# An audio tower on one core: new stage orders on every engine, keys blocked by 64 rows, rounding on ScalarE, and an earlier plan, pads and expert weights

## The chip, the cores and the metric

The kernel runs on one core of one Trainium2 chip. The metric is the device time of one execution in microseconds (us), lower is better. The core has five engines that run their own instruction queues in order and meet at semaphores: TensorE (PE, with its weight loads PEld), VectorE (DVE), ScalarE (ACT), GpSimd (POOL) and SyncE (SP), which issues transfers.

## What is computed

The reference takes 64 sequences of 125 positions and 192 channels and applies, each with a residual after the first:

```python
h = L0_tok(x)                      # depthwise conv of 7 taps, pointwise, relu, max pool by 2, 2-D DFT (real part), layer norm
h = h + L0_attn(layernorm(h))      # 8 heads, relative positions (Transformer-XL shift), softmax
h = h + L0_ffn(layernorm(h))       # rms norm, int8 activations, ternary weights: bitlinear, silu(gate) * up, bitlinear
h = h + L1_attn(layernorm(h))      # 12 query heads on 3 key heads, rotary, softmax
h = h + L1_ffn(layernorm(h))       # router over 8 experts, the best one: silu(x w1) * (x w2) @ w3, times its probability
```

## The kernel before

**Two loops.** The tile loop takes 32 tiles of two sequences (62 positions each after pooling, in 64 lanes). The expert loop then takes tiles of 128 tokens that share an expert.

**The tile loop** is cut into some 95 stages, named by layer: `t_` (token layer), `a_` (first attention), `f_` (quantised feed-forward), `b_` (second attention), `r_` (router). Each engine has a list of `(lag, stage)` pairs, written by hand, and `overlapped` runs it: in round n a stage of lag k works on tile n - k. So one round holds five tiles at different layers, an engine does its stages in the order of its list, and a stage that waits holds up all that stand behind it on its engine. Rounds at either end, where some tiles don't exist, are unrolled; the rest is a hardware loop.

**Stages that the text speaks of.**

- PE: `a_project` makes queries and keys into banks a0 and a2. It waits until ScalarE has copied both parts of the previous tile's transposed heads (`a_copy_heads_lo`, `a_copy_heads_hi`), because these lie in the banks that it and its neighbours write. `a_relative` multiplies queries with relative keys, `a_output` is the output projection, `f_transpose_y` and `f_down` end the feed-forward, `b_output` ends the second attention, `f_transpose_x` starts the feed-forward.
- ScalarE: `a_expo` and `b_expo` are the softmax exponentials (8 and 12 activations), `t_middle_tap` the convolution's middle tap, `a_copy_x`, `t_copy_x`, `b_copy_o` and others copy PSUM banks to SBUF, `normalise` applies a layer norm.
- DVE: `t_convolve_1` and `_2` (the other six taps), `a_residual`, `f_residual`, `b_residual` (each with the moments of the next norm), `b_rotate`, `b_key_blocks` (the keys copied into 8 and 4 masked blocks), `quantise` (scale, then rounding by adding and subtracting a large constant).
- POOL: inverse square roots and shifts of the norms, in tiny operations, and the scatter of each tile's rows to the experts' regions in DRAM (`r_scatter`).
- SP: loads the next `x_tok`, and writes the relative scores to DRAM and reads them back shifted (`a_skew`).

**Between the loops** the last scatter must land; then DVE makes the plan (how many tiles each expert has, where they start) in some 40 tiny steps, SP writes padding rows behind each expert's rows and waits for them, and POOL loads w1 and w2 of all experts in four groups. w3 (3 MB) was loaded by SP at the very start.

The wait that matters most below, in `a_project` and unchanged by the diff:

```python
pe.wait_ge(a_xTr, m + 1)
after_previous(pe, a_or, 2 * m)      # both copies of tile m - 1
```

Of the kernel before, what the change touches and what calls it, by code (L numbers as in the profile page):

```python
# [86 lines left out]
def audio_tower(nc, x, taps, w_pw, b_pw, dft, dft_seq, gamma, beta,  # L87
                wq0, wk0, wv0, wo0, bo0, rk_feat, wrk, bias_q, w_in, g_in, w_out, g_out,
                wqkv1, wo1, rope, blocks, ident_in, router_w, router_b, w1, w2, w3, tri, real, prefer, region, steps, tokens, out):
# [5 lines left out]
    with ctx:  # L95
# [21 lines left out]


# [3 lines left out]
        c_dft = lp("c_dft", [P, KT, 2 * D])  # L122
# [8 lines left out]
        pooled = lp("pooled", [P, KT, 2, T])  # L131
        hT = lp("hT", [P, KT, 2, TP])
# [9 lines left out]
        c_bias_q = lp("c_bias_q", [P, 2, HP])  # L142
        rk = lp("rk", [P, HP, REL])
# [9 lines left out]
        rel_tok = lp("rel_tok", [P, 2, REL, HP])  # L153
        rel_skew = lp("rel_skew", [P, 2, T, HP])
# [29 lines left out]
        c_blocks = lp("c_blocks", [P, 2 * REP])  # L184
# [8 lines left out]
        kBD_lo = lp("kBD_lo", [P, 2 * REP, P])  # L193
# [28 lines left out]
        ssq = {k: lp(f"ssq_{k}", [P, 1]) for k in ("x", "y")}  # L222
        amax = {k: lp(f"amax_{k}", [P, 1]) for k in ("x", "y")}
# [10 lines left out]
        def bank(name):  # L234
# [70 lines left out]
        WEIGHT_GROUPS, GE = 4, NE // 4  # L305
        w_group = sem("weights_group")
# [27 lines left out]
        def weights_of(w, e):  # L334
            return w[:, bass.ds(e, 1), :].rearrange("p a n -> p (a n)")

        block = ctx.enter_context(nc.Block())
        LOADS_T, LOADS_A, LOADS_F, LOADS_B = 9 * 16, 8 * 16, 5 * 16, 11 * 16
# [19 lines left out]
        def _(sp):  # L358
# [33 lines left out]
            sp.dma_start(w3_sb[:, :, :, :], w3.rearrange("e (k p) d -> p e k d", p=P)).then_inc(w_e, 16)  # L392
# [6 lines left out]
            sp.dma_start(c_tokens[:, :], tokens).then_inc(w_b, 16)  # L399

# [4 lines left out]
            def a_skew(m):  # L405

                written = 16 * m + 16 if isinstance(m, int) else sp.snap(16 * m + 16)
                used = m if isinstance(m, int) else sp.snap(m)
                after_previous(sp, a_rel, 32 * m)
                sp.wait_ge(a_rs, 2 * m + 2)  # L410
                sp.dma_start(rel_dram, rel_tok[:, :, :, :].rearrange("p a r h -> p (a r h)")).then_inc(a_wr, 16)
                sp.wait_ge(a_wr, written)
                if not first(m):
                    sp.wait_ge(a_shift, used)
                for b in range(2):
                    sp.dma_start(
                        rel_skew[TP * b:TP * b + TP, :, :, :].rearrange("p a s h -> p a (s h)"),
                        bass.AP(rel_dram.tensor, b * TP * 2 * RW + (T - 1) * HP,
                                [[2 * RW - HP, TP], [RW, 2], [1, T * HP]])).then_inc(a_rel, 16)
# [3 lines left out]

            sp.wait_ge(r_scattered, 16 * TILES)
            sp.wait_ge(planned, 1)
            sp.wait_ge(pads_ready, 1)
            for e in range(NE):
                at = sp.value_load(plan[0:1, PAD_ROW + e:PAD_ROW + e + 1], min_val=0, max_val=NE * CAP)
                sp.dma_start(routed[bass.ds(at, P), :], pad_rows[:, :]).then_inc(pads_written, 16)
            sp.wait_ge(pads_written, 16 * NE)  # L430
# [21 lines left out]
        def _(pool):  # L452
            for dst, value in ((half[:, :], -0.5), (c_eps[:, 0:1], EPS), (c_eps[:, 1:2], EPS_RMS), (c_eps[:, 2:3], 1.0 / D),
                               (c_eps[:, 3:4], 1.0 / HID0), (c_eps[:, 4:5], -1.0)):
                pool.memset(dst, value).then_inc(half_set, 1)
            pool.wait_ge(half_set, 6)
# [37 lines left out]
            def scale_and_shift(k):  # L494

                def stage(m):
# [4 lines left out]
                    pool.wait_ge(var_eps[k], 2 * m + 2)  # L501
                    pool.tensor_tensor(out=rstd[k][:, :], in0=var[k][:, :], in1=half[:, :],  # L502
                                       op=ALU.pow).then_inc(rstd_ready[k], 1)
                    pool.wait_ge(rstd_ready[k], m + 1)
# [3 lines left out]
            t_scale, a_scale, f_scale, b_scale = (scale_and_shift(k) for k in ("t2", "a", "f", "b"))  # L508

# [8 lines left out]
            def r_scatter(m):  # L518
                pool.wait_ge(r_slot, m + 1)
                pool.wait_ge(r_row, m + 1)  # L520
                pool.wait_ge(b_kept, m + 1)

# [4 lines left out]
                (2, a_keep), (5, b_scale), (3, f_inv_sqrt_y), (1, t_inv_sqrt), (1, t_scale), (5, r_scatter),  # L527
                (3, f_scale), (2, a_scale), (2, f_inv_sqrt_x)))

            pool.wait_ge(r_scattered, 16 * TILES)  # L530
            for g in range(WEIGHT_GROUPS):
                es = slice(g * GE, (g + 1) * GE)
                for w, src, r in ((w1_sb, w1, slice(0, KB)), (w2_sb, w2, slice(KB, P))):
                    pool.dma_start(w[:, es, :], src[es, 0:P, :].rearrange("e p n -> p e n")).then_inc(w_group, 16)
                    pool.dma_start(w12_hi[r, es, :], src[es, P:D, :].rearrange("e p n -> p e n")).then_inc(w_group, 16)
                pool.wait_ge(w_group, 64 * (g + 1))
                for e in range(GE):
                    pool.tensor_tensor(out=w_spare[:, g * GE + e:g * GE + e + 1], in0=half[:, :], in1=half[:, :],
                                       op=ALU.add).then_inc(w_ready, 1)
# [14 lines left out]
        def _(pe):  # L554
# [32 lines left out]
            def t_pointwise(m):  # L587
                pe.wait_ge(t_conv, m + 1)
                for lo, hi, at in ((0, P, 0), (P, D, 2 * PAIRS)):
                    dst = pt[0:hi - lo, at:at + 2 * PAIRS]  # L590
                    mm(dst, c_wpw[:, 0, lo:hi], conv_lo[:, :, :].rearrange("p b s -> p (b s)"), stop=False)
                    mm(dst[:, 0:PAIRS], c_wpw[:, 1, lo:hi], conv_hi[:, :], start=False, stop=False)
                    last = mm(dst[:, PAIRS:2 * PAIRS], c_wpw[:, 2, lo:hi], conv_hi[:, :], start=False)
                last.then_inc(t_pw, 1)

            def t_dft(m):
                pe.wait_ge(t_h, m + 1)
                for kt in range(KT):
                    last = mm(pt[:, 0:2 * D], hT[:, kt, :, :].rearrange("p b s -> p (b s)"), c_dft[:, kt, :],
                              start=kt == 0, stop=kt == KT - 1)  # L600
                last.then_inc(t_z, 1)
# [16 lines left out]
            def a_project(m):  # L618
# [5 lines left out]
                for hp in range(HP):  # L624
                    for w, dst, r, sig in ((c_wq0, pa0, slice(0, KB), a_q), (c_wk0, pa2, slice(KB, P), a_k)):
                        last = mm(dst[:, hp * P:(hp + 1) * P], w[r, 1, hp * P:(hp + 1) * P], a_xT[r, 1, :],
                                  start=False, stop=hp == HP - 1)
                        if hp == HP - 1:
                            last.then_inc(sig, 1)

            def a_relative(m):
                pe.wait_ge(a_kr, m + 1)
                pe.wait_ge(a_qrr, m + 1)
                pe.wait_ge(a_qwr, m + 1)
                for hp in range(HP):
                    for h2, (dst, sig) in enumerate(((pa0, a_r1), (pa2, a_r2))):
                        r = slice(h2 * TP, (h2 + 1) * TP)
                        last = mm(dst[:, 0:RW].rearrange("p (r h) -> p r h", h=HP)[:, :, hp], qr[r, hp, :], rk[r, hp, :])
                        if hp == HP - 1:
                            last.then_inc(sig, 1)  # L640

            def a_project_v(m):
                pe.wait_ge(a_rs, 2 * m + 2)
                banks = ((pa0, a_v1), (pa2, a_v2))
                for b, (dst, sig) in enumerate(banks):
                    for h2 in range(2):
                        mm(dst[h2 * TP:(h2 + 1) * TP, 0:HP * DV], a_xT[:, 0, b * TP:(b + 1) * TP], c_wv0[:, 0, h2, :], stop=False)
                for b, (dst, sig) in enumerate(banks):
                    r = slice(b * KB, (b + 1) * KB)
                    for h2 in range(2):  # L650
                        mm(dst[h2 * TP:(h2 + 1) * TP, 0:HP * DV], a_xT[r, 1, b * TP:(b + 1) * TP], c_wv0[r, 1, h2, :],
                           start=False).then_inc(sig, 1)
# [103 lines left out]
            def b_scores(m):  # L756
                pe.wait_ge(b_qTr, m + 1)
                pe.wait_ge(b_kBDr, m + 1)
                for b in range(2):
                    rows = slice(b * TP, (b + 1) * TP)  # L760
                    for dst, kt, kbd, n in ((pb0, 0, kBD_lo, 2 * REP), (pb1, 1, kBD_hi, REP)):
                        last = mm(dst[rows, 0:n * T].rearrange("p (h s) -> p h s", h=n), qT1[:, kt, rows],
                                  kbd[:, :, b * TP:b * TP + T])
# [765 lines left out]
```

## Time and profile before

| | |
|---|---|
| median of 3 runs | 1322.16 us (1320.11 to 1323.41) |
| profiled execution, its own time | 1322.74 us |
| its span, first to last instruction | 1320.9 us |
| mean granted TensorE clock | 0.921 of full speed |
| tile loop with its ends | about 0 to 1084 us |
| gap until the first expert tile | about 1084 to 1119 us |
| expert loop | about 1119 to 1321 us |

The profile is one execution. Its engine rows give start and length of groups of instructions in us from the span's start; a bracket tells how long the engine had been idle and what ended that. The time outside the span (1.8 us) is launch and end.

### The profile page before, as it was taken

What the parts mean: (1) busy time and instruction counts of PE and PEld (TensorE: products, weight loads), DVE (VectorE), ACT (ScalarE), POOL (GpSimd) and SP (SyncE); (2) the same over time, 40 slices, a digit from 0 to 9 for tenths busy, and PEclk for the clock granted to TensorE, in tenths of its full rate; (3) what the DMA queues carried; (4) which work ended last, traced back from release to release, by engine and by line L of the source; (5) the groups of instructions that cost most, each with busy time, mean ns of one, the idle gap of its engine ahead of it and who ended that gap; (6) DMA issues with size and microseconds to landing.
All of it is one profiled execution on the core that took longest, in us unless ns stands there. A gap on an engine that the chain in (4) does not pass through costs nothing.

```text
span 1320.9 us, 30155 instructions
## 1 busy us (share of the span) xinstructions
PE 1055.9 (80%) x9022; PEld 815.8 (62%) x9055; DVE 935.2 (71%) x2986; ACT 729.0 (55%) x2417; POOL 357.7 (27%) x980
## 2 busy tenths in 40 slices
PE   2578888888888888888888888888886530888885
PEld 1456666666666666666666666666664320777774
DVE  2268888887888888888888788888886531455553
ACT  1436767666666666666666666666665310333331
POOL 2012233322223332323332222233332112122221
PEclk9979999999999999999999999999999655999999
DMA  8100111111111111111111111111110017111111
GB/s 286 36 30 30 30 42 35 44 41 44 39 35 35 35 35 35 35 41 35 35 38 47 43 40 35 35 35 35 35 36 30 7 49 208 45 53 52 51 54 37
DMA packets 47102, 64.03 MB, mean 48 GB/s; under 512 B 6557, under 2 KB 38080, under 8 KB 46944
## 3 DMA queue, kind: packets, MB, share of 16 engines
q1 hardware_dynamic: 41600, 47.99, 11.7%
q0 software_dynamic: 5472, 15.67, 3.8%
q8 instruction: 15, 0.25, 0.1%
q14 instruction: 15, 0.12, 0.0%
HBM read 36.57 MB, written 27.37 MB: 48 GB/s over the span
## 4 chain that ended last, share of the span: by engine, by line
issue 48%; DVE 17%; POOL 15%; PE 7%; ACT 4%; DMA 4%; SPq 2%; POOLq 1%; DVEq 0%; ACTq 0%
PE bank_a L556 3%; DMA w_hi<-in_w 2%; PE bank_b L556 1%; DVE f_gate L1216 1%; DVE conv_hi L1124 1%; DVE amax_y L1217 1%; POOL rstd_f L502 1%; DVE o L1198 1%; POOL rstd_b L502 1%; POOL rstd_t L475 1%; POOL rstd_a L502 1%; POOL rstd_y L486 1%; POOL hold_a L515 1%; DVE conv_lo L1120 1%; DVE res_b L1258 1%
## 5 line engine op out<-in xcount | busy, mean ns | idle before, releaser
L1120 DVE SCALAR_TENSOR_TENSOR conv_lo<-xT_lo,c_taps,conv_lo 128x248 f32<-128x248 f32 x192 | 90.1, 470 | 33.2 <-ACT conv_hi L890 23.6
L480 POOL TENSOR_TENSOR var_y<-ssq_y,c_eps 128x1 f32<-128x1 f32 x32 | 6.1, 190 | 344.8 <-ACT f_sq L987 344.8
L1399 DVE COPY w_now<-w_sb 128x512 f32 x34 | 14.5, 427 | 106.1 <-PE bank_a L556 103.1
L556 PE MATMUL bank_a<-e_xT,w_now 128*128 128x128 f32 x544 | 70.2, 283 | 23.8 <-DVE e_gate L1404 22.9
L556 PEld LDWEIGHTS bank_a<-e_xT,w_now 128*128 128x128 f32 x544 | 64.7, 195 | 33.0 <-DVE w_now L1400 29.2
L965 ACT ACTIVATE b_in<-res_b,norm_shift_f,rstd_f 128x192 f32<-128x192 f32 x32 | 17.5, 546 | 120.0 <-POOL norm_shift_f L505 120.0
L1016 ACT ACTIVATE p<-bank_b,max 128x62 f32<-128x62 f32 x384 | 80.6, 336 | 5.4 <-DVE max L1295 5.4
L556 PE MATMUL bank_a<-c_wv,a_xT 64*64 64x384 f32 (+1 forms) x512 | 80.2, 506 | 0.1
L1065 ACT ACTIVATE e_tanh<-bank_a 128x512 f32<-128x512 f32 x34 | 20.3, 597 | 108.7 <-PE bank_a L556 108.7
L556 PE MATMUL bank_a<-a_xT,c_wq 64*128 64x128 f32 (+1 forms) x512 | 74.8, 288 | 1.7 <-ACT a_xT L856 1.6
L556 PE MATMUL bank_a<-c_wo,oT 128*128 128x192 f32 x384 | 74.6, 347 | 1.9 <-ACT oT L856 1.9
L1286 DVE TENSOR_TENSOR kBD_lo<-bank_b,c_blocks 128x1024 f32<-128x1024 f32 x32 | 39.2, 1225 | 49.9 <-PE bank_b L559 49.9
L939 ACT ACTIVATE p<-s,max 128x62 f32<-128x62 f32 x256 | 64.1, 334 | 13.4 <-DVE max L1187 13.4
L556 PE MATMUL bank_a<-rk,qr 64*128 64x123 f32 x512 | 53.6, 373 | 22.1 <-ACT kBD L856 18.0
L556 PE MATMUL bank_a<-a_xT,c_wk 64*128 64x128 f32 (+1 forms) x512 | 69.2, 281 | 0.0
L556 PEld LDWEIGHTS bank_a<-a_xT,c_wq 64*128 64x128 f32 (+1 forms) x512 | 62.6, 191 | 10.7 <-ACT a_xT L856 2.8
L556 PEld LDWEIGHTS bank_a<-c_wo,oT 128*128 128x128 f32 x384 | 64.8, 198 | 3.9 <-ACT oT L856 2.6
L1124 DVE SCALAR_TENSOR_TENSOR conv_hi<-xT_hi,c_taps,conv_hi 128x124 f32<-128x124 f32 x192 | 65.8, 343 | 0.0
L556 PE MATMUL bank_b<-c_wqkv,b_xT 128*128 128x288 f32 x128 | 64.1, 650 | 1.3 <-ACT b_xT L856 1.3
L556 PEld LDWEIGHTS bank_a<-rk,qr 64*128 64x128 f32 x512 | 45.3, 261 | 30.4 <-ACT kBD L856 30.4
L556 PEld LDWEIGHTS bank_a<-a_xT,c_wk 64*128 64x128 f32 (+1 forms) x512 | 62.6, 191 | 0.0
L856 ACT ACTIVATE f_xqT<-bank_f 128x128 bf16<-128x128 bf16 x64 | 13.8, 268 | 87.3 <-PE bank_f L559 87.3
(259 smaller groups left out, 3128.5 us busy)
## 6 DMA issues: line engine op xcount, KB each, us to landing
rel_scores<-rel_tok SPq DMA_DIRECT2D x32, 492.0 KB, 2.6
rel_skew<-rel_scores SPq DMA_DIRECT2D x64, 124.0 KB, 2.8
x_tok<-in_x SPq DMA_DIRECT2D x32, 187.5 KB
w_sb<-in_w POOLq DMA_DIRECT2D x8, 512.0 KB, 6.0
e_rest<-routed SPq DMA_DIRECT2D x34, 97.0 KB
e_tok<-routed SPq DMA_DIRECT2D x34, 96.0 KB, 1.9
w_sb<-in_w SPq DMA_DIRECT2D x1, 3072.0 KB, 19.2
w_hi<-in_w POOLq DMA_DIRECT2D x8, 256.0 KB, 6.3
```

What stands on the lines that cost most here:

```text
L475: pool.tensor_tensor(out=rstd[k][:, :], in0=var[k][:, :], in1=half[:, :], op=ALU.pow).then_inc(rstd_ready[k], 1)
L502: pool.tensor_tensor(out=rstd[k][:, :], in0=var[k][:, :], in1=half[:, :], op=ALU.pow).then_inc(rstd_ready[k], 1)
L556: return nc.tensor.matmul(dst, lhsT, rhs, start=start, stop=stop)
L856: return nc.scalar.activation(dst, src, ACT.Copy)
L939: last = nc.scalar.activation(p0[:, h, 0:T], s0[:, h, :], ACT.Exp, bias=max0[:, h:h + 1])
L965: nc.scalar.activation(dst, src, ACT.Identity, scale=rstd[k][:, :], bias=shift[k][:, :]).then_inc(done, 1)
L1016: last = nc.scalar.activation(p1[:, h, 0:T], src[:, at * T:(at + 1) * T], ACT.Exp, bias=max1[:, h:h + 1])
L1065: nc.scalar.activation(e_tanh[:, :], pa0[:, :], ACT.Tanh, scale=0.5).then_inc(e_tanhr, 1)
L1120: c.mark(v.scalar_tensor_tensor(conv_lo[:, :, :], xT_lo[:, :, k:k + PAIRS], c_taps[:, 0, k:k + 1], conv_lo[:, :, :], ALU.mult, ALU.add))
L1124: ins = v.scalar_tensor_tensor(conv_hi[:, :], xT_hi[:, k:k + PAIRS], c_taps[:, 1, k:k + 1], conv_hi[:, :], ALU.mult, ALU.add)
L1286: v.tensor_tensor(kBD_lo[:, :, :], pb1[:, 0:P].unsqueeze(1).broadcast_to([P, 2 * REP, P]), c_blocks[:, :].unsqueeze(2).broadcast_to([P, 2 ...
L1399: v.tensor_copy(w1_now[:, :], weights_of(w1_sb, e)).then_inc(e_lo_set, 1)
```

## The change

It has these parts.

1. **Orders.** The lists of PE, ScalarE, DVE and POOL are new. Some stages move across the round's seam: `a_transpose` from lag 2 to 1, `b_probs_transpose` and `b_values` from 5 to 4, `f_silu` and `f_quantise_y` from 3 to 4, `a_normalise` from 2 to 3, `b_normalise` from 4 to 5, `r_scatter` from 5 to 6.
2. **Rounding.** DVE only finds the scale; ScalarE rounds in two activations (times scale plus the constant, then minus the constant), and POOL makes the dequantising factors.
3. **Blocks by 64 rows.** Keys of the second attention go into 4 masked blocks for each half of 64 partitions, and scores, the high channels of the pointwise product and of the DFT are multiplied with 64 rows or columns at a time. Pooling and relu of the high channels use all 128 partitions.
4. **Queries.** DVE makes `qr` alone; ScalarE makes `qw` from it with four activations.
5. **Relative scores** lie head by head: PE writes them contiguously, DVE reads them contiguously, and the shifted read from DRAM has rows of 62 numbers (248 bytes) where it had 248 numbers (992 bytes).
6. **Plan and pads.** The plan takes 13 larger steps and doesn't wait for the last scatter. The pads (twice the rows) are written before the last tile's scatter, which waits for them.
7. **Weights.** w3, w1 and w2 of four experts are loaded on ScalarE's queue in the tile loop (`t_copy_z`, tile 2); the other four experts on POOL's after it.

```diff
+        lp("early_weights", [P, EARLY, 3, HID1])
...
             def t_copy_z(m):
-                act.wait_ge(t_z, m + 1)
+                if isinstance(m, int) and m == 2:
+                    act.dma_start(w3_sb[:, :, :, :], w3.rearrange("e (k p) d -> p e k d", p=P)).then_inc(w_e, 16)
+                    load_weights(act, slice(0, EARLY), w_early)
+                act.wait_ge(t_z, 2 * m + 2)
...
+            sp.wait_ge(pads_placed, 1)
+            sp.wait_ge(r_scattered, 16 * (TILES - 1))
+            for e in range(NE):
+                at = sp.value_load(pads_at[0:1, e:e + 1], min_val=0, max_val=NE * CAP)
+                sp.dma_start(routed[bass.ds(at, 2 * P), :].rearrange("(a p) w -> p a w", p=P),
+                             pad_rows[:, :].unsqueeze(1).broadcast_to([P, 2, ROW])).then_inc(pads_written, 16)
             sp.wait_ge(r_scattered, 16 * TILES)
...
+            def f_round(k, work, dst, done):
+                def stage(m):
+                    act.wait_ge(qsc_ready[k], m + 1)
+                    nc.scalar.activation(work, work, ACT.Identity, scale=qsc[k][:, 0:1], bias=magic[:, 0:1]).then_inc(rounded_of[k], 1)
+                    act.wait_ge(rounded_of[k], m + 1)
...
+                    nc.scalar.activation(dst, work, ACT.Identity, bias=magic[:, 1:2]).then_inc(done, 1)
...
             overlapped(pe, (
-                (1, t_transpose), (5, b_probs_transpose), (3, a_transpose_heads), (5, b_values), (3, a_output),
-                (5, b_transpose_o), (4, f_transpose_y), (2, a_transpose), (5, b_output), (4, f_down), (2, a_project),
...
+                (1, t_transpose), (3, a_transpose_heads), (5, b_transpose_o), (2, a_project), (4, f_transpose_y),
+                (5, b_output), (4, f_down), (3, a_output), (2, a_relative), (4, b_transpose), (1, t_pointwise),
+                (4, b_project), (2, a_scores), (2, a_project_v), (4, b_transpose_qk), (1, t_dft), (5, r_transpose),
+                (3, f_transpose_x), (4, b_scores), (1, t_dft_seq), (5, r_route), (2, a_probs_transpose),
+                (3, f_project_up), (3, f_project_gate), (5, r_rank), (4, b_probs_transpose), (2, a_values),
+                (4, b_values), (1, a_transpose)))
...
             overlapped(act, (
-                (1, t_copy_x), (5, b_copy_probs), (3, a_copy_heads_hi), (3, a_copy_heads_lo), (1, t_middle_tap),
...
+                (3, a_copy_probs), (5, b_copy_probs), (2, a_normalise_in), (4, f_square_y), (2, a_copy_x),
+                (1, t_copy_x), (3, a_copy_heads_hi), (1, t_middle_tap), (5, b_copy_o), (4, f_round_y),
+                (3, a_copy_heads_lo), (4, f_copy_y), (2, a_copy_k), (2, a_bias_qw), (4, b_normalise_in),
+                (2, a_copy_rel_odd), (2, a_copy_rel_even), (4, b_copy_x), (3, f_normalise_in), (3, f_square_x),
+                (4, b_copy_v), (1, t_relu), (5, r_normalise_in), (2, a_copy_v1), (2, a_copy_v0), (3, f_round_x),
+                (4, b_copy_q), (5, r_keep), (5, r_copy_x), (3, f_copy_x), (1, t_copy_z), (2, a_expo), (4, b_expo),
+                (5, r_expo), (3, f_tanh_gate)))
...
             overlapped(dve, (
...
+                (4, f_silu), (3, a_normalise), (5, b_normalise), (4, f_quantise_y), (1, t_convolve_1), (2, a_bias_q),
+                (5, b_residual), (4, f_residual), (1, t_convolve_2), (3, a_residual), (1, t_pool), (4, b_rotate),
+                (3, f_quantise_x), (4, b_key_blocks), (2, a_max_scores), (4, b_max_scores), (1, t_moments),
+                (5, r_choose), (5, r_choose_one), (1, t_norm), (5, r_slots)))
```

## Rows read from the trace of the kernel before

**Rows 1.** The page: busy us of the engines, share of the span, instructions

```profile
PE 1055.9 (80%) x9022; PEld 815.8 (62%) x9055; DVE 935.2 (71%) x2986; ACT 729.0 (55%) x2417; POOL 357.7 (27%) x980
```

**Rows 2.** Timeline of PE: `a_project` in two pairs of rounds (start, length)

```profile
193.99 1.15 PE L556 MATMUL bank_a<-a_xT,c_wq 128*128 128x128 f32 x8
...
223.37 1.15 PE L556 MATMUL bank_a<-a_xT,c_wq 128*128 128x128 f32 x8
...
499.78 1.15 PE L556 MATMUL bank_a<-a_xT,c_wq 128*128 128x128 f32 x8
...
502.64 0.27 PE L556 MATMUL bank_a<-a_xT,c_wk 64*128 64x128 f32 x1
...
530.49 1.15 PE L556 MATMUL bank_a<-a_xT,c_wq 128*128 128x128 f32 x8
```

**Rows 3.** One microsecond: busy PE, PEld, DVE, ACT, POOL, granted clock, DMA

```profile
507.00:508.00 1.00, 1.00 (x3) 0.78 (x3) 0.34 (x1) 0.86 (x2) 0.93 (x2) 0.50 0.00 0
```

**Rows 4.** Timeline of ScalarE, one round

```profile
516.17 0.69 ACT L983 ACTIVATE f_tanh<-bank_f,dequant_x 128x512 f32<-128x512 f32 x1
...
517.52 2.00 ACT L939 ACTIVATE p<-s,max 128x62 f32<-128x62 f32 x8 [0.28 <-DVE max L1187]
...
527.49 0.55 ACT L965 ACTIVATE a_in<-res_a,norm_shift_t,rstd_t 128x192 f32<-128x192 f32 x1
```

**Rows 5.** Timeline of DVE, one round

```profile
500.15 0.34 DVE L1315 TENSOR_TENSOR res_m<-res_b,bank_b 128x192 f32<-128x192 f32 x1
...
503.14 0.69 DVE L1176 SCALAR_TENSOR_TENSOR qr<-bank_a,c_bias_q 128x512 f32<-128x512 f32 x1
...
504.35 0.47 DVE L1120 SCALAR_TENSOR_TENSOR conv_lo<-xT_lo,c_taps,conv_lo 128x248 f32<-128x248 f32 x1
...
506.03 0.34 DVE L1124 SCALAR_TENSOR_TENSOR conv_hi<-xT_hi,c_taps,conv_hi 128x124 f32<-128x124 f32 x1
...
507.66 0.74 DVE L1216 SCALAR_TENSOR_TENSOR f_x<-f_in,rstd_x,c_gin 128x192 f32<-128x192 f32 x1 [1.29 <-POOL rstd_x L486]
...
509.08 0.14 DVE L1221 TENSOR_TENSOR dequant_x<-quant_unit_x,wsc 128x1 f32<-128x1 f32 x1
...
510.02 0.41 DVE L1274 TENSOR_TENSOR rot_c<-bank_b,c_rope 128x240 f32<-128x240 f32 x1
...
511.38 0.41 DVE L1141 TENSOR_REDUCE pooled<-bank_t 128x124 f32<-128x248 f32 x1
```

**Rows 6.** Timeline: POOL's norm factors, the norm behind them, ScalarE's copies

```profile
502.21 0.18 POOL L498 TENSOR_TENSOR var_f<-meanvar_f,c_eps 128x1 f32<-128x1 f32 x1 [2.57 <-DVE meanvar_f L1107]
...
503.48 0.55 ACT L965 ACTIVATE b_in<-res_b,norm_shift_f,rstd_f 128x192 f32<-128x192 f32 x1 [3.84 <-POOL norm_shift_f L505]
...
509.12 0.86 ACT L856 ACTIVATE vBD<-bank_b 64x48 f32<-64x48 f32 x4 [0.94 <-PE bank_b L556]
```

**Rows 7.** Timeline at the start: SP's issues behind w3, and PE

```profile
17.35 11.83 SPq L393 DMA_DIRECT2D c_tri<-in_tri  x1
...
36.14 1.10 PE L559 MATMUL bank_t<-ident,x_tok 125*128 125x125 f32 x4 [7.64 <-DMA x_tok<-in_x]
```

**Rows 8.** Timeline between the loops

```profile
1070.25 1.04 POOL L524 DMA_INDIRECT routed<-moe_row,slot_now  x1 [0.49 <-issue]
...
1079.99 0.15 DVE L1355 RECIPROCAL moe_row<-exp_sum 128x1 f32<-128x1 f32 x1
...
1083.76 0.17 DVE L1370 TENSOR_TENSOR tiles_of<-filled,c_region 128x8 f32<-128x8 f32 x1 [3.62 <-DMA routed<-moe_row,slot_now]
...
1095.01 8.66 SPq L429 DMA_DIRECT2D routed<-pad_rows  x8
...
1118.83 0.69 PE L559 MATMUL bank_t<-ident,e_tok 128*128 128x128 f32 x2 [39.62 <-DMA e_tok<-routed]
```

**Rows 9.** Transfers: issues, KB each, median us from issue to landing

```profile
rel_skew<-rel_scores SPq DMA_DIRECT2D x64, 124.0 KB, 2.8
...
routed<-pad_rows SPq DMA_DIRECT2D x8, 193.0 KB, 6.0
```

More of the change, by code:

```diff
@@ L526, in _ @@
             overlapped(pool, (
-                (2, a_keep), (5, b_scale), (3, f_inv_sqrt_y), (1, t_inv_sqrt), (1, t_scale), (5, r_scatter),
-                (3, f_scale), (2, a_scale), (2, f_inv_sqrt_x)))
+                (4, f_dequant_y), (6, r_scatter), (4, f_scale), (3, a_scale), (5, b_scale), (3, f_inv_sqrt_x),
+                (3, f_dequant_x), (2, a_keep), (1, t_inv_sqrt), (1, t_scale), (3, f_inv_sqrt_y)))
             pool.wait_ge(r_scattered, 16 * TILES)
[L531 to L539, printed above, removed]
+            for e, landed in w_late.items():
+                load_weights(pool, slice(e, e + GE), landed)
+            for landed, es in ((w_early, range(EARLY)), *((landed, range(e, e + GE)) for e, landed in w_late.items())):
+                pool.wait_ge(landed, 64)
+                for e in es:
+                    pool.tensor_tensor(out=w_spare[:, e:e + 1], in0=half[:, :], in1=half[:, :], op=ALU.add).then_inc(w_ready, 1)
             out_rows = out.rearrange("b t c -> (b t) c")
@@ L910, in a_copy_x, with a_bias_qw @@
                 copy(a_xT[KB:P, 1, :], pa0[0:KB, P:2 * P]).then_inc(a_xTr, 1)
+            def a_bias_qw(m):
+                act.wait_ge(a_qrr, m + 1)
+                after_previous(act, a_s, 2 * m)
+                for hp in range(HP):
+                    last = nc.scalar.activation(qw[:, hp, :], qr[:, hp, :], ACT.Identity, bias=bias_step[:, hp:hp + 1])
+                last.then_inc(a_qwr, 1)
             def a_copy_k(m):
-                act.wait_ge(a_k, m + 1)
+                act.wait_ge(a_qk, 2 * m + 2)
                 after_previous(act, a_s, 2 * m)
@@ L1043, in _ @@
             overlapped(act, (
-                (1, t_copy_x), (5, b_copy_probs), (3, a_copy_heads_hi), (3, a_copy_heads_lo), (1, t_middle_tap),
-                (2, a_normalise_in), (5, b_copy_o), (4, f_copy_y), (2, a_copy_x), (4, b_normalise_in), (2, a_copy_k),
-                (3, f_normalise_in), (4, b_copy_x), (3, f_square_x), (2, a_copy_rel_odd), (2, a_copy_rel_even),
-                (4, b_copy_v), (5, r_normalise_in), (3, f_copy_x), (1, t_relu), (2, a_copy_v0), (4, b_copy_q),
-                (5, r_copy_x), (3, f_tanh_gate), (2, a_copy_v1), (2, a_expo), (1, t_copy_z), (3, f_square_y),
-                (2, a_copy_probs), (4, b_expo), (5, r_expo), (5, r_keep)))
+                (3, a_copy_probs), (5, b_copy_probs), (2, a_normalise_in), (4, f_square_y), (2, a_copy_x),
[5 more added lines that the diff above has]
+                (5, r_expo), (3, f_tanh_gate)))
             def e_copy_x(j):
```

321 lines of the change are left out of this document (172 added, 149 removed).

## The prediction

> **What bounds the kernel now.** I read the page first, then the timeline of each engine over one round of the tile loop, the granted clock over the same round, and the timelines of the start and of the gap between the loops. The page shows no engine at its limit: PE is busy for 80%, DVE 71%, ScalarE 55% [rows 1]. So the loop is read round by round. `a_project` starts at 193.99 and 223.37, a round of 29.38 us; later it starts at 499.78 and 530.49, a round of 30.71 [rows 2]. What differs is the clock: in the later rounds there is a stretch at 0.50 of full speed, which is 1.2 instead of 2.4 GHz [rows 3]; it comes behind PE's waits for the second attention's norm. So a round costs 29.38 by its own order and 1.33 by the clock. ScalarE works without a gap from 517.52 to 527.49 and then waits: its next norm comes after an idle 3.84 us [rows 4, 6]. DVE is nearly always at work, with a wait of 1.29 for an inverse square root [rows 5]. Ahead of the loop PE waits 7.64 us for the second tile's `x`, because SP's issue of a tiny table stood 11.83 us behind w3 [rows 7]. Between the loops, the last slots are ready at 1079.99 and the first expert transpose starts at 1118.83 [rows 8]: 38.8 us.
>
> **The tile loop: a round laid out by hand.** The work that leaves DVE (rounding, `qw`, half the key blocks) goes mostly to ScalarE. Since engines run in order, I follow the new lists instead of adding up busy time. Two pieces follow each other in a ring.
>
> *First, from `a_expo` to `a_copy_heads_lo`, all on ScalarE.* The stretch of 9.97 us [rows 4] holds `a_expo`, `t_copy_z`, `f_square_y`, `a_copy_probs`, `b_expo`, `r_expo`, `r_keep`, `t_copy_x`, `b_copy_probs`, both head copies and `t_middle_tap`. In the new list the first piece is the same without `t_copy_z` and `r_keep` (0.6 together), and with `f_tanh_gate` (0.6, being pipelined), `a_normalise_in` (0.55), `a_copy_x` (0.65, from four similar copies in 0.86 [rows 6]), `b_copy_o` (0.4) and `f_round_y`. Rounding is new: two activations of 512 columns, each between the 0.55 of 192 columns and somewhat over the 0.69 of `f_tanh`, which also has 512 [rows 4]; I take 0.69 twice, 1.4, with bounds of 1.1 and 1.6. That is 9.97 - 0.6 + 0.6 + 0.55 + 0.65 + 0.4 + 1.4 = 13.0, and 0.4 of handovers: 13.4 us.
>
> The Trainium skill (ScalarE: Activation LUTs, What ACT_TABLE_LOAD costs) prices an activation at 186 ns, 0.833 ns a column and 93 ns for each operand read from a column of SBUF; for `f_tanh` that is 0.71, and the trace agrees with 0.69. By it the first rounding, with two such operands, would be an estimated 0.80, 0.11 a round more, and the sum below 1372.
>
> `a_project` must wait for this whole piece: it needs both head copies, the second now stands behind `f_round_y`, and `f_round_y` behind DVE's scale, which in turn needs the silu. PE has only transposes and small products meanwhile and runs dry for some 4 us ahead of `a_project`. Behind the waiting `a_project` on PE stand `f_transpose_y`, `b_output`, `f_down` and `a_output`, and DVE's three residuals wait for those.
>
> *Second, from `a_project` back to `a_expo`.* `a_project` 3.0 (499.78 to 502.91 with its tail [rows 2]); `f_transpose_y` and `b_output` 0.9 at the same rate; DVE's `b_residual`, `f_residual` and `a_residual` 2.99 (500.15 to 503.14) with `t_convolve_2` between them, 2.02 (504.35 to 506.37) [rows 5]; POOL's factors 1.3 (502.21 to 503.48 [rows 6]); `f_normalise_in` and its square 1.0; `b_copy_v` 0.9 [rows 6]; `b_rotate` 1.4 (510.02 to 511.38); the scale of x 1.45 (507.66 to 509.08) [rows 5]; `f_round_x` twice 0.55, the 192-column norm [rows 4]; then `b_copy_q`, `r_keep`, `r_copy_x`, `f_copy_x` and `t_copy_z` in front of `a_expo`, five of about 0.4, 2.0. That makes 18.0, and 0.6 of handovers: 18.6.
>
> So a round is 13.4 + 18.6 = 32.0 us at full clock. The idle piece ahead of `a_project` is longer than the waits after which the clock falls today, and `a_project` and what follows lie on the ring, so I add the same 1.33: 33.3. Against 30.71 that is 2.6 more in some 25 full rounds (the first ones, with missing layers, I leave as they are): **+65 us**. Bounds: 32.0 without a clock loss (+32), and 34.5 with twice that loss (+95).
>
> **What is hidden.** Blocking by 64 rows changes PE's scores, pointwise product and DFT by between -1.0 and +1.0 us a round, as the halves run side by side or not; none stands on the ring, the work beside it being `b_copy_v` and `b_rotate`; if that cover goes, up to 1 us a round, +25. Fewer key columns, `qr` alone, and contiguous relative scores relieve DVE and PE where they wait anyway: 0. `qw` costs ScalarE four activations of about 0.25 while it waits for POOL: 0. POOL's dequantising factors, some 0.2 each, lie beside the same waits: 0.
>
> **The start.** Without w3, SP issues the second `x` some 12 us earlier, and PE's 7.64 is free. But PE now has `a_transpose` of tile 0, with the relative keys and the weight sums, ahead of the second `t_transpose`. I take **-6**, bounds -8 and 0.
>
> **Weights on ScalarE's queue.** Five large issues go out in an early round. SP's row shows what the next issue does behind w3: 11.83 us [rows 7], with other loads in front of it. ScalarE stands still meanwhile, and `a_expo` behind it. Some is covered by DVE's weight rounding in that round. I take **+8**, bounds 0 and +15.
>
> **Between the loops.** The pads start when the next to last scatter has landed, about 1073 (issued at 1070.25), so 7 us ahead of the last slots. Eight issues take 8.66 and a landing 6.0 [rows 8, 9]: 7.7 after the slots. The last scatter waits for that, then takes the 3.8 of 1079.99 to 1083.76; the plan is done beside it. SP's table loads and the first rows' transfer take about 6.5 (each pad step of 1.08 has one such load). So the first transpose is at 18 instead of 38.8, with the first four experts' weights there: **-21**, bounds -15 and -25, by pads that land in 12 us or in about 3.
>
> **Sum**, against the profiled execution's own 1322.7, which is within 0.1% of the median: 1322.7 - 6 + 8 - 21 + 65 = **1369 us**.
>
> **Rivals.**
>
> *The loop gets no slower.* If ScalarE reaches `a_copy_heads_lo` while PE is still at its own work, `a_project` waits for nothing, and the relief of DVE (nearly full today) and of PE counts. For it speaks that each of the three engines then has only some 25 us of work a round. Against it, the ring above is made of stages that each wait for the one before. Rounds of 29.4 to 30.7 would give 1304 - 33 to 1304, I take 1292. It decides at (1322.7 - 1303.7) / 25 = 0.76 over 30.71: a round of 31.5.
>
> *The clock doesn't fall.* Rounds of 32.0 give 1303.7 + 32 = 1336. For it: the first rounds of today keep the full clock. Against: longer idle.
>
> *Short rows.* The shifted read of the relative scores has rows of 248 bytes; now the 992-byte rows land 2.8 us after the issue [rows 9]. By the layout they would land about 1 us ahead of need. Landing twice as late, they would put `a_expo` 1.3 us later: +33, 1402. The Trainium skill (DMA: Bandwidth & Descriptors, Specifications) asks for 512 bytes or more for full rate, which speaks for it; no run here shows such rows yet.
>
> *No net change*: a round of about 31.5, as priced.
>
> **Chances.** Forecast (1350 to 1400) 0.50; clock doesn't fall (1327 to 1350) 0.16; short rows or worse 0.04: slower 0.70. The loop no slower: faster 0.25. No change 0.05; a difference of 0.3% is about what a measurement of this kernel can tell. The predicted time is the likeliest case's. The range leaves out half of the faster cases' lower end and what lies above the short rows: 1292 to 1402; the forecast's own is 1350 to 1400.
>
> **What would show it.** In the profile after: `a_project` starts 32 to 34.5 us apart, PE idle some 4 us ahead of it with ScalarE's copy of the heads as releaser, `a_copy_heads_lo` right behind two roundings of 0.7; a stretch of 0.50 clock in most rounds from `a_project` on; ScalarE still for 5 to 15 us once, at its weight issues; 15 to 20 us from the last slots to the first expert transpose. I am wrong if rounds are under 31.5, if PE's wait ahead of `a_project` is short, or if PE rather than ScalarE ends the ring.

## The result, and the profile after

The changed kernel takes 1399.93 us (median of 10, 1396.03 to 1404.56) against 1322.79 us (10 runs beside it): a ratio of 1.058, interval 1.0546 to 1.0612. That is 77 us slower. The forecast was 1369, with a range of 1350 to 1400: the direction is right, and the time lies on the upper edge of the range (five of the ten runs are above 1400).

First the page, with the rows of `a_project` and of the relative scores. Compare the engines with [rows 1]: VectorE gave up 117 us of work, ScalarE took up 117, and PE grew by 18.

```profile
PE 1073.4 (77%) x9278; PEld 820.1 (59%) x9311; DVE 818.6 (59%) x2672; ACT 845.9 (61%) x2673; POOL 370.2 (26%) x1099
...
L588 PE MATMUL bank_a<-a_xT,c_wq 64*128 64x128 f32 (+1 forms) x512 | 118.0, 401 | 128.0 <-ACT oT L892 128.0
...
rel_skew<-rel_scores SPq DMA_DIRECT2D x64, 124.0 KB, 3.0
```

The second line is `a_project`: PE stood 128.0 us ahead of it, all of it for ScalarE's copy of the heads (`oT`). That wait occurs 31 times, so 4.1 us a round. One round in PE's timeline:

```profile
614.49 0.38 PE L591 MATMUL bank_b<-ident,o 128*128 128x128 f32 x2
619.04 2.07 PE L588 MATMUL bank_a<-a_xT,c_wq 128*128 128x128 f32 x8 [4.17 <-ACT oT L892]
...
624.39 0.40 PE L591 MATMUL bank_f<-ident,f_yq 128*128 128x128 bf16 x4
```

PE is done with its small transposes at 614.87, waits 4.17 us, and then needs 2.07 us for the eight products that took 1.15 [rows 2]. The whole of `a_project` takes 5.35 us, to the start of the next stage at 624.39. On ScalarE, the piece of the round that ends there:

```profile
605.30 2.00 ACT L984 ACTIVATE p<-s,max 128x62 f32<-128x62 f32 x8
...
616.93 0.81 ACT L1025 ACTIVATE f_gate<-f_gate,magic,qscale_y 128x512 f32<-128x512 f32 x1
617.78 0.72 ACT L1031 ACTIVATE f_yq<-f_gate,magic 128x512 bf16<-128x512 f32 x1
618.41 0.58 ACT L892 ACTIVATE oT<-bank_a 128x512 f32<-128x512 f32 x1
624.83 0.60 ACT L892 ACTIVATE f_yqT<-bank_f 128x512 bf16<-128x512 bf16 x1 [5.84 <-PE bank_f L591]
```

From `a_expo` at 605.30 to the end of `a_copy_heads_lo` at 618.99 ScalarE works with one gap of 0.39. The two roundings, 0.81 and 0.72, stand right ahead of the copy for which PE waits, and then ScalarE itself waits 5.84 us for PE. The Trainium skill (ScalarE: Activation LUTs, What ACT_TABLE_LOAD costs) would make these two an estimated 0.80 and 0.71, and the trace agrees.

The clock in the same round (one microsecond a row: busy PE, PEld, DVE, ACT, POOL, granted clock):

```profile
617.00:618.00 1.00, 0.00 (x0) 0.00 (x0) 1.00 (x5) 0.97 (x2) 0.83 (x3) 0.56 0.00 0
620.00:621.00 1.00, 1.00 (x7) 1.00 (x6) 0.00 (x0) 0.00 (x0) 0.00 (x0) 0.50 0.00 0
624.00:625.00 1.00, 1.00 (x14) 0.88 (x13) 0.46 (x1) 0.17 (x1) 0.00 (x0) 1.00 0.00 0
```

It goes down to 0.50 (1.2 GHz) while PE stands still, stays there through nearly all of `a_project`, and is back when that ends. Before, the stretch at 0.50 lay behind PE's waits for the second attention's norm [rows 3]. VectorE's `qr` marks the rounds:

```profile
590.42 0.69 DVE L1237 SCALAR_TENSOR_TENSOR qr<-bank_a,c_bias_q 128x512 f32<-128x512 f32 x1 [5.95 <-PE bank_a L588]
...
624.54 0.69 DVE L1237 SCALAR_TENSOR_TENSOR qr<-bank_a,c_bias_q 128x512 f32<-128x512 f32 x1 [5.96 <-PE bank_a L588]
```

A round is 34.12 us where it was 30.71, and VectorE, which was busy for 25.8 of the 30.7 us before, now waits 5.96 us in one place. The issues of the weights on ScalarE's queue, in the third round:

```profile
82.13 0.55 ACT L1025 ACTIVATE f_x<-f_x,magic,qscale_x 128x192 f32<-128x192 f32 x1 [4.65 <-DVE qscale_x L1281]
...
83.87 0.44 ACTq L937 DMA_DIRECT2D w_sb<-in_w  x1
...
84.35 7.21 ACTq L349 DMA_DIRECT2D w_sb<-in_w  x1
91.59 1.20 ACTq L350 DMA_DIRECT2D w_sb<-in_w  x1
92.82 0.61 ACTq L349 DMA_DIRECT2D w_sb<-in_w  x1
93.47 1.12 ACTq L350 DMA_DIRECT2D w_sb<-in_w  x1
94.63 0.49 ACT L892 ACTIVATE z_sb<-bank_t 128x384 f32<-128x384 f32 x1 [10.34 <-issue]
```

ScalarE stands 10.34 us; 7.21 of it is the issue right behind w3. Between the loops:

```profile
1181.48 9.36 SPq L444 DMA_DIRECT2D routed<-pad_rows  x8
...
1192.19 0.15 DVE L1412 RECIPROCAL moe_row<-exp_sum 128x1 f32<-128x1 f32 x1
...
1193.89 0.42 POOL L558 TENSOR_TENSOR pool_spare<-half 128x1 f32<-128x1 f32 x1 [7.81 <-DMA routed<-pad_rows]
...
1199.98 9.84 SPq L456 DMA_DIRECT2D e_tok<-routed  x2
...
1208.59 0.69 PE L591 MATMUL bank_t<-ident,e_tok 128*128 128x128 f32 x2 [17.17 <-DMA e_tok<-routed]
```

From the last slots to the first expert transpose it is 16.4 us, where it was 38.8 [rows 8]. The balance, from the starts of `qr` of tiles 0, 1, 2 and 31, the last slots, the first expert transpose and the end of the span:

| stretch | before | after | difference |
|---|---|---|---|
| to `qr` of tile 0 | 49.70 | 42.21 | -7.5 |
| tile 0 to 1 | 29.65 | 26.52 | -3.1 |
| tile 1 to 2 (weights issued) | 31.59 | 46.47 | +14.9 |
| tile 2 to 31, 29 rounds | 881.0 | 986.9 | +105.8 |
| tile 31 to the last slots | 88.0 | 90.1 | +2.1 |
| gap to the first expert transpose | 38.8 | 16.4 | -22.4 |
| expert loop to the end | 202.1 | 188.5 | -13.6 |
| sum | 1320.9 | 1397.1 | +76.2 |

### The profile page after: what moved, and what is told of

The parts are those of the page before. It is cut to its first block, busy times and chain, and to the rows that moved or that the text cites. A ratio compares the mean times of both kernels' runs of the same rounds, so it can differ in the third digit from the quotient of the medians.

```text
span 1397.1 us, 30963 instructions
## 1 busy us (share of the span) xinstructions
PE 1073.4 (77%) x9278; PEld 820.1 (59%) x9311; DVE 818.6 (59%) x2672; ACT 845.9 (61%) x2673; POOL 370.2 (26%) x1099
## 4 chain that ended last, share of the span: by engine, by line
issue 35%; PE 25%; DVE 15%; ACT 10%; POOL 9%; DMA 3%; SPq 1%; POOLq 1%; ACTq 1%; DVEq 0%
PE bank_a L588 10%; PE bank_t L588 6%; PE bank_b L588 5%; PE bank_b L591 2%; POOL routed L559 2%; DVE max L1350 2%; ACT p L984 2%; DVE f_gate L1278 2%; POOL rstd_f L519 2%; ACT p L1078 1%; DVE amax_y L1279 1%; DVE f_y L1299 1%; ACT f_sq L1048 1%; DVE f_gate L1298 1%; DMA rel_skew<-rel_scores 1%
## 5 line engine op out<-in xcount | busy, mean ns | idle before, releaser
L588 PE MATMUL bank_a<-a_xT,c_wq 64*128 64x128 f32 (+1 forms) x512 | 118.0, 401 | 128.0 <-ACT oT L892 128.0
L588 PEld LDWEIGHTS bank_a<-a_xT,c_wq 64*128 64x128 f32 (+1 forms) x512 | 102.5, 297 | 143.5 <-ACT oT L892 115.8
L1237 DVE SCALAR_TENSOR_TENSOR qr<-bank_a,c_bias_q 128x512 f32<-128x512 f32 x32 | 22.1, 692 | 181.6 <-PE bank_a L588 181.6
L892 ACT ACTIVATE f_yqT<-bank_f 128x512 bf16<-128x512 bf16 x32 | 19.1, 597 | 174.6 <-PE bank_f L591 174.6
L588 PE MATMUL bank_a<-a_xT,c_wk 64*128 64x128 f32 (+1 forms) x512 | 110.7, 390 | 0.0
L588 PEld LDWEIGHTS bank_a<-a_xT,c_wk 64*128 64x128 f32 (+1 forms) x512 | 103.8, 299 | 0.0
L515 POOL TENSOR_TENSOR var_f<-meanvar_f,c_eps 128x1 f32<-128x1 f32 x32 | 10.6, 330 | 280.1 <-DVE meanvar_f L1170 280.1
L588 PE MATMUL bank_t<-c_dft,hT 128*64 128x384 f32 (+1 forms) x192 | 53.1, 517 | 1.4 <-ACT hT L933 1.4
L892 ACT ACTIVATE v<-bank_a 128x384 f32<-128x384 f32 x64 | 27.9, 488 | 41.4 <-PE bank_a L588 41.4
L588 PE MATMUL bank_b<-w_sb,e_y 128*128 x272 | 50.2, 328 | 2.0 <-DVE e_row L1477 2.0
```

What stands on the lines that cost most here:

```text
L588: return nc.tensor.matmul(dst, lhsT, rhs, start=start, stop=stop)
L892: return nc.scalar.activation(dst, src, ACT.Copy)
L1237: v.scalar_tensor_tensor(qr[:, :, :], pa0[:, :].rearrange("p (h t) -> p h t", h=HP), DK ** -0.5, c_bias_q[:, 1, :].unsqueeze(2).broadcast_ ...
```

## The experiments

Each starts from the changed kernel unless it says otherwise. "Round" is the time between two `a_project`, or two `qr`, in the full rounds.

**One stage moved (e1).** `a_copy_heads_lo` ahead of `f_round_y`:

```diff
-                (1, t_copy_x), (3, a_copy_heads_hi), (1, t_middle_tap), (5, b_copy_o), (4, f_round_y),
-                (3, a_copy_heads_lo), (4, f_copy_y), (2, a_copy_k), (2, a_bias_qw), (4, b_normalise_in),
+                (1, t_copy_x), (3, a_copy_heads_hi), (3, a_copy_heads_lo), (1, t_middle_tap), (5, b_copy_o),
+                (4, f_round_y), (4, f_copy_y), (2, a_copy_k), (2, a_bias_qw), (4, b_normalise_in),
```

> One stage is moved in ScalarE's list: a_copy_heads_lo stands right behind a_copy_heads_hi, ahead of the middle tap, b_copy_o and f_round_y. Theory (the ring through a_copy_heads_lo and the clock): a_project starts some 3.1 us earlier in a round (the copy would end at 615.8 where it now ends at 619.0), PE's wait of 4.2 us shrinks to about 1, the clock doesn't fall before a_project, which then takes 3 us and not 5.2; a round goes from 34.1 to 29 to 30.5 us and the time to 1256 to 1300. Rival (ScalarE has too much work, wherever the copy stands): the round falls by under 1 us, 1370 to 1400. Rival (the waits only move behind f_round_y, to f_transpose_y): round of 32 to 33, 1335 to 1365.

1239.64 us, 0.936 of before (0.9327 to 0.9395), and rounds of 28.7 us: both better than the theory's own ranges. PE, and the clock:

```profile
594.75 1.16 PE L588 MATMUL bank_a<-a_xT,c_wq 128*128 128x128 f32 x8 [1.00 <-ACT oT L892]
...
623.49 1.16 PE L588 MATMUL bank_a<-a_xT,c_wq 128*128 128x128 f32 x8 [0.88 <-ACT oT L892]
```

```profile
594.75:623.47 28.72, 25.30 (x245) 18.31 (x246) 21.92 (x76) 24.08 (x79) 9.73 (x31) 1.00 0.13 40
```

The wait is 1.0, the clock 1.00 for the whole round, the round 28.7. The wait is 3.2 us shorter and the clock gives back 2.27 (e5, below), together the 5.4 us by which the round fell. The same stages, with the same work on each engine, are 160 us faster by the place of one copy. That shows that the changed kernel's rounds wait for this copy, as the prediction said, and it refutes the thought that ScalarE has too much to do: it is busy for 24 us in this round as in the 34.12 of the changed kernel.

**The clock alone (e3, e5).** 24, then 18 products more for PE, in its wait, into columns that nobody reads:

```diff
                 pe.wait_ge(a_xTr, m + 1)
+                for _ in range(18):
+                    mm(pa0[:, 2 * P:3 * P], ident[:, :], c_wq0[:, 0, 0:P])
                 after_previous(pe, a_or, 2 * m)
```

> PE gets 24 more products of 128x128 in each round, into columns of a bank that nobody reads, between the transposes and the wait of a_project: some 3.5 us of work in a wait of 4.2. Nothing else changes. Theory (the clock falls because PE stands still ahead of a_project): the clock stays at full speed, a_project takes 3.0 us and not 5.2, a round 31.9 and not 34.1, the time about 1338. Rival (the clock falls for another reason, or a_project is slow for another): no change, 1395 to 1405, or slower by what the products delay.

> The same as with 24 extra products, but with 18, which at 0.224 us each (48 half products in 5.52 us with their tail) take 4.0 us and so end ahead of the release of a_project; 24 took 5.4 and held it up by 1.0. Theory (the clock costs a round 2.2 us): rounds of 31.8 to 32.0, 1336 to 1345. Rival (the gain of the run with 24 is something else): no faster than that run, 1365 to 1372.

With 24: 1368.41 us; with 18: 1336.17. The 24 were sized too long, as the first two rows show (with 24): `a_project` starts at 608.94, 1.1 us after the copy of the heads ended at 607.86. The other two rows are of the run with 18.

```profile
603.58 5.52 PE L588 MATMUL bank_a<-c_wq,ident 128*128 128x128 f32 x48
608.94 1.06 PE L588 MATMUL bank_a<-a_xT,c_wq 128*128 128x128 f32 x8
```

```profile
622.82 1.16 PE L588 MATMUL bank_a<-a_xT,c_wq 128*128 128x128 f32 x8 [0.16 <-ACT oT L894]
```

```profile
590.00:621.85 31.85, 29.30 (x285) 22.42 (x284) 22.16 (x76) 24.15 (x79) 10.19 (x32) 1.00 0.11 36
```

The round is 31.85 with the clock at 1.00 throughout: the fallen clock costs 34.12 - 31.85 = 2.27 us a round, some 64 us in all. Useless work makes the kernel 4.6% faster than the changed one. It doesn't shorten the ring, which still takes 31.85.

**Rounding back on VectorE: both (e2), y alone (e6).** The edit, here for y:

```diff
                 v.reciprocal(qsc[k][:, 0:1], unit[k][:, :]).then_inc(qsc_ready[k], 1)
+                if k == "x":
+                    return
+                dve.wait_ge(qsc_ready[k], m + 1)
+                c.link(v.tensor_scalar(work, work, qsc[k][:, 0:1], MAGIC, ALU.mult, ALU.add))
+                after_previous(dve, f_ypose, m)
+                v.tensor_scalar(f_yq[:, :], work, MAGIC, None, ALU.subtract).then_inc(f_yqr, 1)
...
-                (1, t_copy_x), (3, a_copy_heads_hi), (1, t_middle_tap), (5, b_copy_o), (4, f_round_y),
+                (1, t_copy_x), (3, a_copy_heads_hi), (1, t_middle_tap), (5, b_copy_o),
```

> Both roundings go back to VectorE, in the stages that find the scale; the orders stay. Theory: the copy of the heads comes 1.5 us earlier, since f_round_y no longer stands ahead of it, but VectorE's rounding of x delays the key blocks and the scores' maximum by some 0.7; the clock still falls; 0.8 to 1.5 us a round, 1358 to 1378. Rival (the work on ScalarE is the bound): 2.5 us leave ScalarE in a round, so 2.5 a round, about 1330. Rival (the rounding costs nothing where it is): 1400.

> Only the rounding of y goes back to VectorE; x is still rounded by ScalarE. Theory (only what stands ahead of a_copy_heads_lo on ScalarE counts): as with both on VectorE, rounds of 30.4 at full clock and up to 33 where the clock falls, 1320 to 1335. Rival (ScalarE's total work is the bound): 1.5 of the 2.5 us are taken off, so 1.5 of 2.5 of the gain, about 1357.

Both: 1328.02 us, ratio 1.002 (0.9997 to 1.0049). y alone: 1329.04, 1.005 (1.0015 to 1.0089), with single runs from 1323 to 1347. The time of the first is the rival's number and outside the theory's, so it alone decided nothing; the second does: with x still rounded by ScalarE the gain is the same, so of the two only the rounding that stands ahead of `a_copy_heads_lo` counts. The size was missed because the clock doesn't fall in every round now. `a_project` in the first, at half and at full clock:

```profile
617.44 2.07 PE L588 MATMUL bank_a<-a_xT,c_wq 128*128 128x128 f32 x8 [2.69 <-ACT oT L892]
...
682.61 1.16 PE L588 MATMUL bank_a<-a_xT,c_wq 128*128 128x128 f32 x8 [2.69 <-ACT oT L892]
```

After waits of the same 2.69 us the clock is down in one round and not in another; the rounds go 33.1, 32.1, 30.4 and again (with y alone they lie between 30.2 and 32.9, in no regular order). 30.4 is 31.85 less the 1.5 of the rounding.

**The order right, rounding on VectorE (e8).** The moved copy with both roundings back on VectorE.

> a_copy_heads_lo behind a_copy_heads_hi, and both roundings on VectorE. Theory (a ring of stages, no engine at its limit): ScalarE's 2.5 us less gain nothing, the rounding of x on VectorE puts the scores' maximum and a_expo some 0.3 to 0.7 later; rounds of 28.7 to 29.4, 1238 to 1262. Rival (ScalarE, at work for 25 of 28.7 us, is the bound): rounds of 27, about 1190. Rival (the relief of VectorE is what made the round short): rounds of 30 or more, 1280 and up.

1235.90 us, 0.9347 of before (0.9321 to 0.9373), where e1 has 0.9361 (0.9327 to 0.9395): not to be told apart, and a little better than the range that was expected.

```profile
595.59:624.30 28.71, 25.14 (x246) 18.31 (x246) 23.42 (x80) 22.00 (x75) 10.15 (x31) 1.00 0.13 40
```

VectorE does 1.5 us more and ScalarE 2.1 less, and the round is 28.7 as in e1. With this order the moved rounding, one of the large parts of the change, gains and costs nothing; in the order in which it came, that of y alone cost 71 us (e6).

**The weights' issues (e4, e7).** In three rounds, ahead of ScalarE's copy of the keys (e4), or at the head of its list, in `a_copy_probs`, with the moved copy (e7):

```diff
...
             def a_copy_probs(m):
+                if isinstance(m, int) and m == 0:
+                    act.dma_start(w3_sb[:, :, :, :], w3.rearrange("e (k p) d -> p e k d", p=P)).then_inc(w_e, 16)
+                elif isinstance(m, int) and m in (1, 2):
+                    load_weights(act, slice(0, EARLY), w_early, (m - 1,))
```

> The five loads of the expert weights on ScalarE's queue go out in three rounds (w3; two; two), each ahead of ScalarE's copy of the keys, where it waits for PE some 5 us. Theory (ScalarE stood 10.3 us at the five issues, 7.2 of it in the one behind w3): the round of 46.5 us falls to about 36, the time by 8 to 12, 1388 to 1392. Rival (that round is held by VectorE's rounding of the weights): no change.

> a_copy_heads_lo behind a_copy_heads_hi, and the five weight loads in three rounds at the head of ScalarE's list (a_copy_probs of tiles 0, 1, 2), so that w3's transfer falls between two writes of the relative scores: in the run with the loads ahead of the copy of the keys, w3 in flight held the first such write for 6.7 us instead of 2.6. Theory (stall at the issues, and the collision of w3 with the scores): the round of 40.8 us falls to 30 to 32 and none grows by over 2: 1229 to 1233. Rival (VectorE's rounding of the weights holds that round): 1239.

e4: 1395.88 us, some 4 below the changed kernel's 1399.93, with intervals that overlap: 8 to 12 were expected. The stall at the issues is gone (the round of 46.5 is 34.2), but the round before grew from 26.5 to 32.6. SP's row shows most of the reason: the second issue waits until the scores of the first are written.

```profile
46.71 0.33 SPq L428 DMA_DIRECT2D rel_scores<-rel_tok  x1
53.46 1.36 SPq L433 DMA_DIRECT2D rel_skew<-rel_scores  x2
```

6.75 us, beside w3's 3 MB (issued at 38.87); in the changed kernel the same pair is 45.59 and 48.19, 2.6 us. That is some 4 of the 6 us by which that round grew. The second placing, with w3 between two such writes, gives 1229.04 us, 0.930 (0.9273 to 0.9334), and that round, 40.8 us in e1, falls to 30.1, as expected. That is the best kernel but for e10, which can't be told from it.

**Further on the ring (e9).** On top of e7: `a_project` waits for the high copy alone, which stands ahead of `t_copy_x`; y is rounded by VectorE.

```diff
-                after_previous(pe, a_or, 2 * m)
+                after_previous(pe, a_or, 2 * m - 1)
...
+                (3, a_copy_heads_hi), (1, t_copy_x), (3, a_copy_heads_lo), (1, t_middle_tap), (5, b_copy_o),
+                (4, f_copy_y), (2, a_copy_k), (2, a_bias_qw), (4, b_normalise_in),
```

> On top of the version with the heads' copies together and the loads spread: a_project waits only for the high copy of the heads (the bank that it writes), that copy stands ahead of t_copy_x, and y is rounded by VectorE, so that f_transpose_y doesn't wait for ScalarE behind it. Theory (a_project still ends ScalarE's piece of the ring): it starts 0.6 to 0.7 us earlier, rounds of 28.0 to 28.2 instead of 28.7, 1208 to 1216. Rival (the ring now goes another way, past a_project): rounds of 28.7, 1226 to 1232.

1231.30 us, 0.929 (0.9241 to 0.9345): nothing gained, the rival's number.

```profile
614.64 1.16 PE L590 MATMUL bank_a<-a_xT,c_wq 128*128 128x128 f32 x8 [0.26 <-ACT oT L894]
...
624.08 0.44 PE L593 MATMUL bank_b<-ident,b_in 128*128 128x128 f32 x2 [1.48 <-ACT b_in L1013]
```

`a_project` waits 0.26 where it was 1.0, and PE waits 1.48 instead of 0.78 for the second attention's norm, behind VectorE's later residual. Part of that is the edit's own doing: VectorE's two rounding steps (0.49 and 0.44 us) now stand ahead of that residual. So the run doesn't show what the earlier start would bring by itself.

**The last experts' weights (e10, e11).** On top of e7, GpSimd loads them after the first expert transpose (`pool.wait_ge(e_xpose, 1)`); e11 is e7 again, beside it.

> On top of the version with the heads' copies together and the loads spread: GpSimd issues the weights of the last four experts only when the first expert tile has been transposed, where it issued them as soon as the last scatter had landed. Theory (those 3 MB share the transfer engines with the first expert tile's rows, which take 8.5 us to land, from 1032.2 to 1040.7, where later tiles take 1.9): the gap from the last slots to the first expert transpose falls from 16.3 to 10 to 11 us, the time by 5 to 6.5, 1222 to 1225; the four experts come so late that their loads are in time. Rival (the rows wait for something else, or the first scatter of results now waits for GpSimd): 1228 to 1231.

> The version with the heads' copies together and the loads spread once more, unchanged, for the comparison with the one above on the same chip: 1227 to 1233.

1226.88 and 1228.36 us (0.9273, 0.9241 to 0.9306; 0.9285, 0.9252 to 0.9318): not to be told apart, so the expected gain of 5 to 6.5 us didn't come. The gap did fall, from e11's 17.3 to 9.3 us, so the rows had waited beside those loads; but the loads then meet the third tile's rows, and the steps are 7.1, 9.8 and 6.8 us where e11 has 6.7, 4.9 and 4.9:

```profile
1031.89 0.69 PE L594 MATMUL bank_t<-ident,e_tok 128*128 128x128 f32 x2 [10.05 <-DMA e_tok<-routed]
...
1048.77 0.52 PE L594 MATMUL bank_t<-ident,e_tok 128*128 128x128 f32 x2 [4.83 <-DMA e_tok<-routed]
```

Most of the gain was given back in the steps right behind.

## Why the prediction was right in direction and short in size

**The ring, first piece.** Forecast 13.4 us from `a_expo` to the end of `a_copy_heads_lo`; 13.69 measured, the two roundings at 1.53 instead of 1.4. The wait of some 4 us ahead of `a_project` came out as 4.17, with the releaser that was named. e1 and e6 show that this wait, with the rounding of y ahead of the copy, is what makes the round long.

**The ring, second piece.** Forecast 18.6; 34.12 - 13.69 - 2.27 = 18.2 at full clock. PE, ScalarE and VectorE in that piece:

```profile
595.71 0.44 PE L591 MATMUL bank_b<-ident,b_in 128*128 128x128 f32 x2 [0.78 <-ACT b_in L1010]
...
601.99 0.87 ACT L892 ACTIVATE v<-bank_a 128x384 f32<-128x384 f32 x2 [1.24 <-PE bank_a L588]
...
602.07 0.16 DVE L1281 RECIPROCAL qscale_x<-quant_unit_x 128x1 f32<-128x1 f32 x1
```

The way there was another than mine in part. As far as the second attention's norm it is the forecast one, over `f_residual` and POOL's factors: PE's only gap, 0.78 us, waits for that norm. From there PE goes on without a gap to the end of `a_project_v`, and ScalarE's copy of v waits for that. The scale of x is ready at 602.23, 0.5 ahead of the rounding that needs it (602.75). So PE's own order ends this piece, with the way over `a_residual` and the scale close behind. The prediction listed that as a sign against it; it changes the length little.

**The clock, the term that was mis-sized.** I took today's loss of 1.33 a round because the wait was the only row; it is 2.27 (e5), because the stretch at 0.50 now covers nearly all of `a_project`. At full clock the forecast was 32.0 and e5 has 31.85, so the two pieces together were right; with 2.27 on top, the forecast would have been 34.3 instead of 33.3, and 34.12 was measured. The bound "twice that loss" held it (32.0 and twice 1.33 are 34.7, not 34.5). The rival "the clock doesn't fall" was priced at 1336 us; e5, where it doesn't, takes 1336.17. That the totals agree is luck, since they are made of different rounds and terms; what e5 confirms is the round at full clock.

**The count.** 2.6 us in 25 rounds were forecast for the loop, +65, with a bound of +95. From tile 2 to 31 it is +105.8, beyond that bound: 3.4 in each of the 23 rounds that were locked at 30.7 before (79), 3.7 to 5.0 in the four ahead of them (18), 3.6 and 5.2 in the last two (9). That I left the first rounds as they were was wrong: they were the short ones before (28.0 to 29.7), and the ring closes as early as that (32.5 to 34.0). Of the 41 us that the forecast lacked here, about half come from the clock's term and the rest from these rounds.

**Weights.** Forecast +8, bound +15; +14.9 with the round's general 3.4 in it. The cover that I counted on, VectorE's rounding of the weights, comes ahead of the issues (ScalarE waits 4.65 us for the first scale at 82.13), not beside them, so nothing was hidden.

**Start and gap.** -6 came out as -7.5, and -21 as -22.4. The tiny table's issue that stood 11.83 us behind w3 [rows 7] still takes 3.37 without it. In the gap the plan lies beside the scatter, as forecast, and the last scatter waited for the pads only until 1193.89, 1.7 us behind the slots, not 7.7; what took its place are the first tile's rows, 8.6 us from the issue to the transpose beside 3 MB of weights.

**Not priced at all:** the expert loop, 13.6 us shorter with the same stages (below). That the time lies inside the range is luck: without this the kernel would have taken some 1413 us. The forecast had the mechanism right and the loop's size too small.

**Rivals.** "The loop gets no slower" was the right worry: one entry of the list decides between rounds of 34.1 and 28.7. "Short rows" had the number nearest to the measured time, 1402, by accident: the rows of 248 bytes land in 3.0 us where those of 992 took 2.8 [rows 9], and VectorE waited for them 7.2 us in all, in 6 rounds. Against the 512 bytes of the Trainium skill (DMA: Bandwidth & Descriptors, Specifications), no price shows here, where a transfer is 124 KB. Blocking by 64 rows, the queries and the contiguous scores were taken at 0 and weren't tried alone; what each of them gives of the 2 us between 30.7 and e1's 28.7, of which the prediction put 1.33 down to the clock, stays open.

## What to carry to other kernels

When engines follow hand-written lists, cost a change by walking the ring of waits, and look for the stage whose result the next engine needs soonest. Work put ahead of it lengthens the ring, and the same work behind it may cost nothing: here the rounding of y cost 71 us ahead of it (e6), and behind it nothing (e8 against e1). A wait on PE can have two prices, its own length and the slow clock that the following products get; here one reordering gave back nearly all of both. A large load isn't free just because it is early: look at what its queue holds up (7.21 us of ScalarE) and at which small transfer is in flight beside it (6.75 us instead of 2.6).

## What the runs showed that was not expected

**Equal waits, unequal clock.** In e2 the clock was down after one wait of 2.69 us and up after another of the same length, in a pattern of three rounds; the loop as a whole then settles at a mean between its two speeds (31.9). The kernel before shows the same: `a_relative`, behind a wait of 1.46 us for the norm and one of 0.62, runs at full clock in an early round, and behind 1.17 and 0.62 it is slowed in a later one:

```profile
199.64 1.16 PE L556 MATMUL bank_a<-rk,qr 64*128 64x123 f32 x16 [0.62 <-ACT kBD L856]
...
505.14 1.87 PE L556 MATMUL bank_a<-rk,qr 64*128 64x123 f32 x16 [0.62 <-ACT kBD L856]
```

So the length of one wait, by which the prediction argued, doesn't decide by itself whether the clock falls; what does stays open.

**Steps of 4.9 and 5.5 us in the expert loop.** A step is the time between two `e_tanh`. The stages and PE's records are the same in both kinds of step. ScalarE and VectorE wait for two products that end within 0.01 us; VectorE goes on 0.25 us after ScalarE in a short step and 0.81 after it in a long one. ScalarE, then VectorE:

```profile
1255.23 0.60 ACT L1128 ACTIVATE e_tanh<-bank_a 128x512 f32<-128x512 f32 x1 [3.17 <-PE bank_a L588]
...
1260.13 0.60 ACT L1128 ACTIVATE e_tanh<-bank_a 128x512 f32<-128x512 f32 x1 [2.60 <-PE bank_a L588]
```

```profile
1255.48 0.43 DVE L1457 COPY w_now<-w_sb 128x512 f32 x1 [1.77 <-PE bank_a L588]
...
1260.94 0.43 DVE L1457 COPY w_now<-w_sb 128x512 f32 x1 [2.34 <-PE bank_a L588]
```

Before, 30 of the 33 steps are long, in the changed kernel 9, in e11 2; the 21 that turned short, at 0.58 us each, make 12.2 of the 13.6 us. The last register instruction in VectorE's queue ahead of the wait ends 0.76 us before those products in the long steps of before and 0.88 in the changed kernel, where both kinds occur. Why the release comes late isn't settled.
